# Softmax denominators from pairwise sums: DVE adds two exponential tiles in bf16, and one ones matmul per head serves both steps

## What was changed

In the second sequence alone, DVE adds the exponentials of steps 2m and 2m + 1 into one bf16 tile (`pair_add`, at each odd step, which waits for the later exponential), and PE runs the ones matmuls once on each sum (`ones`, behind the `pv` of two steps later). The exponentials of this sequence lie in six tiles in place of four, the sums in two. DVE's work on the denominators moves from kt 0 to kt 3 and 5. `qk_evict` stays at kt 0 and 8, and `pj_evict` at the odd steps, but in DVE's order each of them now stands behind the `pair_add` of the odd step before it or of its own step. The first sequence is as it was.

```diff
@@ -137,6 +137,8 @@
     ds = sb("ds", [128, 4, 4, 512], F8, Fb)
 
     exps = sb("exps", [128, 4, 2, 512], BF16, HK)
+    exps1 = sb("exps1", [128, 6, 2, 512], BF16, Cb + 16384)
+    pairs = sb("pairs", [128, 2, 2, 512], BF16, Cb + 28672)
@@ -223,6 +225,10 @@
     def units(w):
 
         return [i for i, n in enumerate(SUM_AT + TERN_AT) if n // KT == w]
+
+    def ex_tile(s, n):
+
+        return exps[:, n % 4] if s == 0 else exps1[:, n % 6]
 
     def x2_tile(s, ti):
         return X2[s, ti // GT].rearrange("h p k f -> p h k f")[:, :, ti % GT, :]
@@ -534,7 +540,9 @@
             for n in range(NST):
                 w, kt = divmod(n, KT)
                 e.wait_ge(*at("sc", s, n))
-                mark(e.activation(exps[:, n % 4, :, :], PS[:, 2 * (n % 2):2 * (n % 2) + 2, :], AF.Exp,
+                if s > 0 and n >= 6 and n % 2 == 0:
+                    e.wait_ge(*at("add", s, (n - 6) // 2))
+                mark(e.activation(ex_tile(s, n), PS[:, 2 * (n % 2):2 * (n % 2) + 2, :], AF.Exp,
                                   scale=ASCALE), "ex", s, n)
                 if w in (NWIN - 2, NWIN - 1):
 
@@ -717,7 +725,7 @@
             def norm_den(w):
 
                 if w >= 0:
-                    e.wait_ge(*at("den", s, w))
+                    e.wait_ge(*(at("den", s, w) if s == 0 else at("onp", s, w * KT // 2 + KT // 2 - 1)))
                     if w >= 2:
                         e.wait_ge(*at("onm", s, w - 2))
                     mark(e.tensor_copy(dsb[:, w % 2, :], PS[:, 6, :]), "dcp", s, w)
@@ -767,11 +775,32 @@
                 e.wait_ge(*at("wmean", "m"))
                 mark(e.reciprocal(cl(c_wr, 3), cl(c_wm, 3)), "wmean", "r")
 
+            def pair_add(m):
+
+                e.wait_ge(*at("ex", s, 2 * m + 1))
+                if m >= 2:
+                    e.wait_ge(*at("onp", s, m - 2))
+                mark(e.tensor_tensor(pairs[:, m % 2, :, :], ex_tile(s, 2 * m), ex_tile(s, 2 * m + 1), ALU.add),
+                     "add", s, m)
+
             for w in range(NWIN):
                 j, qw = divmod(w, 4)
                 for kt in range(KT):
                     n = w * KT + kt
-                    if kt == 0:
+                    if s > 0 and kt % 2 == 1:
+                        pair_add(n // 2)
+                    if s > 0 and kt == 0:
+                        if qw > 0 and j + 1 < NP:
+                            qk_evict(j + 1, 2 * qw - 1, 7)
+                        elif qw == 0 and j > 0:
+                            qk_evict(j, 7, 7)
+                    elif s > 0 and kt == 3:
+                        norm_den(w - 1)
+                        norm_rec(w - 1, 0)
+                    elif s > 0 and kt == 5:
+                        norm_rec(w - 1, 1)
+                        norm_out(w - 1)
+                    elif kt == 0:
                         if qw > 0 and j + 1 < NP:
                             qk_evict(j + 1, 2 * qw - 1, 7)
                         elif qw == 0 and j > 0:
@@ -800,7 +829,7 @@
 
                     if s == 0 and (n - 5 if kt == 8 else n) in TERN_AT and kt != 3:
                         wtern(TERN_AT.index(n - 5 if kt == 8 else n), True)
-                    if kt not in (1, 3) and pj_of(n - 1):
+                    if (s > 0 or kt not in (1, 3)) and pj_of(n - 1):
                         pj_evict(s, e, *pj_of(n - 1), 7)
                     if w >= NWIN - 2:
                         ln2_dve(e, s, 0, (w - NWIN + 2) * KT + kt, 8)
@@ -1080,7 +1109,9 @@
                     e.wait_ge(*at("onm", s, w - 2))
                 for a in range(2):
                     e.matmul(PS[64 * a:64 * a + 64, 4 + w % 2, :], v_tm[:, kt, j * 128 + a * 64:j * 128 + a * 64 + 64],
-                             exps[:, n % 4, a, :], start=kt == 0, stop=kt == KT - 1)
+                             ex_tile(s, n)[:, a, :], start=kt == 0, stop=kt == KT - 1)
+                if s > 0:
+                    return
                 if kt == 0 and w >= 1:
                     e.wait_ge(*at("dcp", s, w - 1))
                 for a in range(2):
@@ -1088,6 +1119,17 @@
                                  exps[:, n % 4, a, :], start=kt == 0, stop=kt == KT - 1)
                 if kt == KT - 1:
                     mark(m, "den", s, w)
+
+            def ones(m):
+
+                w, x = divmod(m, KT // 2)
+                if x == 0 and w >= 1:
+                    e.wait_ge(*at("dcp", s, w - 1))
+                e.wait_ge(*at("add", s, m))
+                for a in range(2):
+                    i = e.matmul(PS[64 * a:64 * a + 64, 6, :], oneb[:, 0:64],
+                                 pairs[:, m % 2, a, :], start=x == 0, stop=x == KT // 2 - 1)
+                mark(i, "onp", s, m)
 
             def scores(n):
                 w, kt = divmod(n, KT)
@@ -1144,8 +1186,13 @@
                 if n >= 2:
                     pv(n - 2)
                     pv(n - 1)
+                if s > 0 and n >= 4:
+                    ones(n // 2 - 2)
             pv(NST - 2)
             pv(NST - 1)
+            if s > 0:
+                ones(NST // 2 - 2)
+                ones(NST // 2 - 1)
             for g in range(NG):
                 for n in range(32):
                     fw, k = divmod(n, 4)
```

More of the change, by code:

```diff
@@ L199, in build_once @@
         setup lodp fmm fold stat rstd xn tr xcp vmm vev qkm qke
-        sc ex den dcp rec onm wred wsum wmean wtn
+        sc ex add onp den dcp rec onm wred wsum wmean wtn
         pj bpa pres st2 rs2 xn2 qc xq xi xtr xt gsc
```

## What the kernel has to compute

```python
q, k, v = (qkv[0], qkv[1], qkv[2])
...
attn = jax.nn.softmax(jnp.einsum('bhnd,bhmd->bhnm', q, k) * ATTN_SCALE, axis=-1)
out = jnp.einsum('bhnm,bhmd->bhnd', attn, v)
```

## The kernel as it stood

| what | value |
|---|---|
| time, median of 3 runs | 2899.53 us (2898.44 to 2899.65) |
| span of the profiled execution, core 4 | 2901.6 us |
| busy over the span: PE, DVE, ACT | 96%, 56%, 53% |
| 1770 to 1900 us (second sequence's attention): PE, ACT, DVE busy of 130 us | 130.00, 116.49, 45.20 us |
| one ones matmul pair, from its start (1788.66 us) to that of the next pair (1788.87 us) | 0.21 us |
| ones matmuls (L1087) on the page | 2048, 393.0 us busy, 380 ns mean |
| exponentials (L537) on the page | 1024, 1021 ns mean |
| scores (L1104) in 2084 to 2089 us, start, then start of the exponential after it | 2086.99, 2087.48 us |

### One profiled run, no edit

One profiled execution on the slowest core, in us unless ns is written; L12 is line 12 of the kernel. 1 busy time (PEld: TensorE's weight loads), 2 busy tenths in 40 slices (PEclk: granted clock), 3 DMA queues, 4 the chain that ended last, 5 costly groups with the idle time before them and its releaser, 6 DMA issues.

```text
span 2901.6 us, 46273 instructions; the slowest of 8 cores (2888.3 to 2901.6 us)
## 1 busy us (share of the span) xinstructions
PE 2776.6 (96%) x15957; PEld 1144.4 (39%) x15957; DVE 1638.1 (56%) x2431; ACT 1545.1 (53%) x1793; POOL 170.8 (6%) x178
## 2 busy tenths in 40 slices
PE   5999999999899999999999999999989999999998
PEld 2333323223344444444443333333334444444443
DVE  5677777786687728346453333333376583662641
ACT  2488888886454415224322888888853252431330
POOL 0000001003102000000000000000130100000000
PEclk9999999999999999999999999999999999999999
DMA  8487765555564332342560000000263324232323
GB/s 190 142 247 234 232 204 183 167 182 147 187 204 156 117 109 95 138 95 80 167 196 8 8 8 8 8 9 1 68 173 95 124 81 146 81 118 91 102 92 113
DMA packets 97661, 348.84 MB, mean 120 GB/s; under 512 B 10144, under 2 KB 14240, under 8 KB 82848
## 3 DMA queue, kind: packets, MB, share of 16 engines
q1 hardware_dynamic: 74944, 282.44, 30.5%
q0 software_dynamic: 22496, 63.45, 7.9%
HBM read 308.10 MB, written 50.33 MB: 124 GB/s over the span
## 4 chain that ended last, share of the span: by engine, by line
PE 81%; DVE 7%; issue 5%; DMA 4%; ACT 2%; POOL 0%; DVEq 0%; SPq 0%; ACTq 0%; POOLq 0%
PE ps_all L1165 28%; PE ps_all L1288 15%; PE ps_all L1104 9%; PE ps_all L1082 8%; PE ps_all L1018 8%; PE ps_all L1087 6%; PE ps_all L1011 3%; PE ps_all L1226 2%; PE ps_all L1262 2%; DVE dsb L729 2%; DMA wv<-w_v 1%; DMA s_x<-xr 1%; DMA xr<-x 1%; DVE wst L756 1%; ACT exps L537 1%
## 5 line engine op out<-in xcount | busy, mean ns | idle before, releaser
L537 ACT ACTIVATE exps<-ps_all 128x1024 bf16<-128x1024 f32 x1024 | 1004.4, 1021 | 287.1 <-PE ps_all L1104 281.5
L1165 PE MATMUL ps_all<-gus,xi_fm 128*128 128x512 fp8e4 x4096 | 920.1, 379 | 10.6 <-DVE hbuf L824 10.6
L556 ACT ACTIVATE silu<-ps_all,col 128x512 f32<-128x512 f32 x256 | 175.9, 687 | 762.6 <-PE ps_all L1165 762.3
L1165 PEld LDWEIGHTS ps_all<-gus,xi_fm 128*128 128x128 bf16 x4096 | 391.7, 98 | 452.9 <-issue 18.0
L1288 PE MATMUL ps_all<-ds,hi_fm 128*128 128x512 fp8e4 x2048 | 452.0, 380 | 2.5 <-DVE hi_fm L979 2.5
L1104 PE MATMUL ps_all<-qk 64*128 64x512 bf16 x2048 | 400.5, 388 | 8.7 <-ACT exps L537 5.2
L1082 PE MATMUL ps_all<-exps,v_tm 128*64 128x512 bf16 x2048 | 405.4, 393 | 0.0
L1087 PE MATMUL ps_all<-exps,oneb 128*64 128x512 bf16 x2048 | 393.0, 380 | 0.0
L1018 PE MATMUL ps_all<-xn_fm,wqk 128*128 128x512 bf16 x1024 | 296.3, 384 | 15.4 <-DVE qk L668 15.4
L1288 PEld LDWEIGHTS ps_all<-ds,hi_fm 128*128 128x128 bf16 x2048 | 198.2, 98 | 233.9 <-issue 5.8
L1104 PEld LDWEIGHTS ps_all<-qk 64*128 64x128 bf16 x2048 | 99.2, 93 | 426.4 <-issue 424.6
(11 more groups left out here) (97 smaller groups left out, 1662.2 us busy)
## 6 DMA issues: line engine op xcount, KB each, us to landing
wst<-w_ffn SPq DMA_DIRECT2D x83, 1024.0 KB, 7.1
gus<-s_g SPq DMA_DIRECT2D x64, 512.0 KB, 3.8
gus<-s_u SPq DMA_DIRECT2D x64, 512.0 KB, 4.8
ds<-s_d SPq DMA_DIRECT2D x128, 256.0 KB, 2.8
xs<-x SPq DMA_DIRECT2D x32, 512.0 KB, 5.3
xr<-x SPq DMA_DIRECT2D x32, 512.0 KB, 4.6
s_x<-xr POOLq DMA_DIRECT2D x32, 512.0 KB, 4.8
rl<-s_x SPq DMA_DIRECT2D x32, 512.0 KB, 4.5
```

Source lines behind the costliest of these rows:

```text
L537: mark(e.activation(exps[:, n % 4, :, :], PS[:, 2 * (n % 2):2 * (n % 2) + 2, :], AF.Exp, scale=ASCALE), "ex", s, n)
L1165: m = e.matmul(PS[:, 2 * (n % 2) + u, :], xi_fm[:, g % 2, cc, k * 128:(k + 1) * 128], gus[:, fw % 2, u, cc * 512:(cc + 1) * 512], start=cc ...
```

## Expected

PE fills the second sequence's attention, and DVE's fixed order makes it wait for evictions: 2899.5 - 52 (ones matmuls) + 171 (28 windows) + 35 (output projection) = 3054 us, range 3005 to 3095.

## Timing with the edit

New time over old: 1.0792, so slower.

| | before | after |
|---|---|---|
| time, median | 2899.59 us | 3127.99 us (3124.49 to 3130.33) |
| ratio, 95% interval | | 1.0792 (1.0776 to 1.0808) |
| span of the profiled core | 2901.6 us (core 4) | 3127.4 us (core 1) |
| mean granted TensorE clock, by core | 0.994 to 0.997 | 0.966 to 0.970 |

The account below looks back on a forecast made before the run.

Parts of the forecast that it names:

- The gain of halving the ones matmuls: Second sequence's attention, PE: one ones pair in two goes, 0.21 us for two steps, 52 us in all.
- ACT at 1.94 us for two steps: Second sequence's attention: ACT needs 1.94 of 2.16 us, so PE's gain fits; 12 other pairs are ACT's.
- The cost of a sum: DVE, 128x1024 bf16 sum: taken at 0.69 us like the 512-element f32 product, 1.4 at most.
- The waits for the eviction: PE waiting for bank 7 in 28 windows: 1.8 us lost at kt 0, 4.0 us at kt 8.
- the hold of the denominators' copy on the ones matmuls: At kt 4 of each window: the denominators' copy on DVE delays the ones matmuls by 0.3 us.
- One row was misread: Kernel before the change: the qk eviction was said to start 0.17 us behind its matmuls.
- The step that failed: 28 windows: stalls of about 6.1 us each, 171 us lost, with no term for a lower clock.
- The output projection: Its eviction follows its step's sum: cycle 3.46 to about 4.9 us, 27 us over 19, some 8 more by denominators.
- The way to the other side: Second sequence: exponentials and sums early enough that evictions never hold PE, only the gain stays, 2850 us; faster: chance 0.05.

## Review

### Why the prediction was right in direction and too small in size

**Main cause.** In DVE's program the evictions of the q and k projection stood behind a sum that waits for an exponential, and at step 8 also behind the denominators' copy, reciprocals and product. PE, which had filled all its time, waited 142 us for them in the 28 windows with the q and k projection, and its clock fell behind the waits, which cost about 68 us more. With only these evictions moved ahead of the sums the kernel took 3038.7 us in place of 3128.0; with the denominators' work spread as well and the output projection's eviction ahead of its sum, 2877.7 us, which is 0.8% faster than before the change, with the same instructions.

**The gain of halving the ones matmuls** was put at 0.21 us for each of 244 pairs of steps, 52 us in all (the product is 51), 47 of it in the 28 windows. It is there, but hidden under the waits: with the order mended these windows took 436.4 us against 483.2, 46.8 less. This step held, and so did the claim that ACT at 1.94 us for two steps leaves room for it.

**The cost of a sum** was taken as 0.69 us from the 512-element f32 product beside it, and it measured 692 ns. The Trainium skill, "VectorE: DVE Perf Modes", section "The perf-mode tier table", lets an add of two bf16 tiles in SBUF run at twice the rate of one that reads f32 tiles or PSUM; the trace agrees, as the sum of 1024 bf16 elements takes the 692 ns of the 512-element f32 product out of PSUM.

**The waits for the eviction** were put at 1.8 us (step 0) and 4.0 us (step 8) a window, 162 us in 28 windows, and the hold of the denominators' copy on the ones matmuls at 0.3 us, 8 in all. They were 1.8 to 2.0 us and 3.3 us, 142.1 in all, with 11.8 us for the copy. The mechanism and the places were right. The two together were 17 us too high, mostly because DVE ran its chain at step 8 in 7.4 us, where 8 had been reckoned. One row was misread on the way: before the change the eviction followed its matmuls by 0.11 us and not by 0.17, which was DVE's idle time; no term of the sum rests on it.

**The step that failed** is the way in which the stalls were priced: each at its length, with the work behind it at full speed. The lower clock behind them was put at nothing, without a reason, and so the sum came to 3054 us. In the 28 windows the granted clock averaged 0.89, about 145 us at 1.2 GHz in place of 2.4. Work that runs at half the clock loses half of that time, 72 us if PE worked through all of it. The balance gives nearly the same: 175.1 us longer, plus the gain of 46.8, less the waits of 142.1 and 11.8, leaves 68. PE's own busy time says it a third time: 503.5 us in these windows, as against 439.3 for the same matmuls in a run whose longest wait there was 1.4 us and whose clock stayed at 1.00.

That the clock falls because of the idle time was shown by filling it: with ten matmuls, whose result is thrown away, in the wait of step 8, and the eviction as late as ever, the clock rose to 0.96 and the kernel took 3093.5 us, 34 less. And the run whose clock stayed at 1.00 (the q and k evictions ahead of the sums, the reciprocals and the product six steps later) had only half of the ones matmuls too, so the smaller load is not what lowers the clock. The Trainium skill, "TensorE: Matmul & The Clock Gate", section "HAM oscillation — how this bites in real kernels", describes a matmul kernel whose waits for DMA bring the clock to half for the next burst of matmuls, and puts the loss at half of the time at the lower clock. By that price, an estimate, 145 us cost 72; the trace agrees within a few us. The waits on that page are longer, about 3 to 5 us; here most were of 1.8 to 3.3 us, and the clock fell all the same.

With this term the forecast would have been 3054 + 72 = 3126 us. That this lies so near the measured 3128 is luck: the waits were put 17 us too high, and this happens to cover 13 us that were missing in the output projection and 5 between it and the last filler.

**The output projection** was put at 35 us lost less 4 gained. Its stretch grew by 44.1 us (76.1 to 120.2). PE's waits for its eviction were 40.2 us, as against 5.1 before, so they grew by the 35 us that had been forecast; but the clock was 0.86 there, as against 0.98, and that again had been put at nothing. In a kernel with the q and k evictions and the denominators already moved, putting this eviction ahead of the sum of its step too brought the stretch from 123.5 to 95.6 us, so the order is most of it. In what is left the sum itself is dearer than had been taken: in the kernel with 95.6 us, four sums in this stretch took 3.45 to 3.54 us in place of 0.69, each beside an f32 addition on POOL, and the eviction behind came late. How much of the time they cost, and how much the denominators and the second layernorm beside them, no run took apart. The 5 us between the last filler of the q and k projection and the first output projection had not been reckoned.

**The way to the other side**, evictions that never hold PE, was priced at 2850 us. The order of the changed program did not bring it about. With another order it came to 2878 us, with 19 us still lost in the output projection.

### What to carry to other kernels

An instruction put into an in-order engine brings its wait with it, and everything behind it inherits that wait: before adding one, list what stands behind it and who needs that, and put the short evictions that feed the bottleneck first. An engine's share of busy time doesn't tell whether new work fits; here DVE carried the same instructions, busy for 1801 us in one order and 1806 in another, for +7.9% and for -0.8%. Where PE fills its time, don't price a stall by its length alone, but look at the granted clock of the stretch behind it: here stalls of 1.8 to 3.3 us cost more than their length, and stalls of up to 1.4 us did not. And look at what an instruction of the new order runs beside: its price in one stretch need not hold in the next.

### What the runs showed of the hardware

Waits of PE of 1.8 to 3.3 us, two in every 23.5 us, lowered the granted clock of the work behind them (mean 0.89), and this cost about 68 us beside 154 us of waits, 0.44 us for each us of waiting. With one wait of 2.7 us in about 20 us the clock was 0.92. With the 3.3 us waits filled by matmuls for 2.3 us, and those of 1.8 to 2.0 us left, it was 0.96. Waits of 1.2 to 1.4 us in 26 windows left it at 1.00. The matmuls that filled the wait, whose result is thrown away, made the kernel 34 us faster.

DVE's sum of two bf16 tiles (128x1024) took 692 ns through most of the attention, but, in the kernel with all evictions ahead of the sums, 3.45 to 3.54 us in four places of the output projection, each time beside POOL's addition of two f32 tiles of 128x1024 (2.36 us) that started 0.5 to 0.6 us after it.
